# A decoder layer on one core: the passage between two phases rebuilt, two tiles turned through DRAM, a scaling moved to GpSimd

**Trace summary.** One profiled execution on the slowest core, in us unless ns is written; L12 is line 12 of the kernel. 1 busy time (PEld: TensorE's weight loads), 2 busy tenths in 40 slices (PEclk: granted clock), 3 DMA queues, 4 the chain that ended last, 5 costly groups with the idle time before them and its releaser, 6 DMA issues.

```text
span 632.3 us, 11887 instructions
## 1 busy us (share of the span) xinstructions
PE 611.9 (97%) x4401; PEld 386.7 (61%) x4401; DVE 436.3 (69%) x776; ACT 221.2 (35%) x438; POOL 330.6 (52%) x337
## 2 busy tenths in 40 slices
PE   5999999999999999999799999999999999999996
PEld 4776787768867787667655464455654555544444
DVE  4868866886778777887987855678456775565434
ACT  6344331343034312467425611157201472113310
POOL 4179675869576965847743232442324521346333
PEclk9999999999999999999799999999999999999999
DMA  6703312321215114342082145420453000520001
GB/s 204 196 19 102 101 35 100 116 83 45 104 27 168 37 65 120 101 114 56 24 187 40 19 67 101 133 50 14 67 102 122 28 0 1 100 66 34 0 1 66
DMA packets 96927, 47.63 MB, mean 75 GB/s; under 512 B 71808, under 2 KB 80768, under 8 KB 96896
## 3 DMA queue, kind: packets, MB, share of 16 engines
q1 hardware_dynamic: 95696, 46.69, 27.9%
q10 hardware_dynamic: 1200, 0.53, 0.3%
HBM read 35.68 MB, written 11.53 MB: 75 GB/s over the span
## 4 chain that ended last, share of the span: by engine, by line
PE 87%; DVE 4%; ACT 3%; POOL 3%; DMA 1%; issue 1%; SPq 0%; POOLq 0%; DVEq 0%; ACTq 0%
PE bank L881 25%; PE bank L1442 13%; PE bank L895 13%; PE bank L796 8%; PE bank L1453 7%; PE bank L1540 6%; PE bank L1402 3%; PE bank L1478 2%; PE bank L1407 2%; PE bank L811 1%; PE bank L1462 1%; DMA xy<-in_x_dram 1%; PE bank L1423 1%; PE bank L1488 1%; PE bank L1505 1%
## 5 line engine op out<-in xcount | busy, mean ns | idle before, releaser
L881 PE MATMUL bank<-x2t_hi,wgu 128*128 128x512 f16 x384 | 145.7, 379 | 0.0
L881 PE MATMUL bank<-x2t_lo,wgu 128*128 128x512 f16 x384 | 145.5, 379 | 0.0
L665 POOL TENSOR_TENSOR fu_lo<-fu,fu_hi 128x512 f16<-128x512 f32 x48 | 56.1, 1169 | 122.1 <-ACT fu_hi L756 122.0
L895 PE MATMUL bank<-wdn,fu_hi 128*128 128x512 bf16 (+1 forms) x204 | 73.5, 367 | 0.0
L895 PE MATMUL bank<-wdn,fu_lo 128*128 128x512 bf16 (+1 forms) x204 | 73.5, 366 | 0.0
L1280 POOL TENSOR_TENSOR rs<-ss_e,neg_half 128x16 f32<-128x16 f32 x16 | 48.5, 3034 | 40.5 <-DVE ss_e L1678 40.5
L762 ACT ACTIVATE th<-bank,tanh_scale 128x512 f32<-128x512 f32 x48 | 32.9, 686 | 103.1 <-PE bank L881 103.0
L881 PEld LDWEIGHTS bank<-x2t_hi,wgu 128*128 128x128 f16 x384 | 37.5, 98 | 47.1 <-issue 3.8
L881 PEld LDWEIGHTS bank<-x2t_lo,wgu 128*128 128x128 f16 x384 | 37.6, 98 | 42.8
L1257 POOL TENSOR_TENSOR raw<-raw,magic 128x512 f32<-128x512 f32 x36 | 50.8, 1411 | 12.6 <-DVE magic L1621 12.6
L1065 DVE SCALAR_TENSOR_TENSOR tu<-th,bank 128x512 f32<-128x512 f32 x48 | 32.7, 681 | 22.6 <-ACT th L762 22.6
(11 more groups left out here) (214 smaller groups left out, 1399.6 us busy)
## 6 DMA issues: line engine op xcount, KB each, us to landing
xy<-in_x_dram SPq DMA_DIRECT2D x32, 256.0 KB, 4.2
x_scratch<-xy SPq DMA_DIRECT2D x16, 256.0 KB, 2.8
x1n<-x_scratch SPq DMA_DIRECT2D x16, 256.0 KB, 3.9
out_dram<-y SPq DMA_DIRECT2D x16, 256.0 KB, 2.0
raw<-in_L_ffn_gate_w_dram SPq DMA_DIRECT2D x12, 256.0 KB, 2.7
raw<-in_L_ffn_up_w_dram SPq DMA_DIRECT2D x12, 256.0 KB, 2.9
raw<-in_L_ffn_down_w_dram SPq DMA_DIRECT2D x12, 256.0 KB, 2.6
x1b<-x_scratch SPq DMA_DIRECT2D x48, 64.0 KB, 2.5
```

Of the source, the lines that this page charges most:

```text
L665: nc.gpsimd.tensor_tensor(fu_lo[:, f, :], fu[:, f % 2, :], fu_hi[:, f, :], ALU.subtract).then_inc(flo_done, 1)
L881: mm = nc.tensor.matmul(bank[first_bank + f % 2][:], wgu[:, w, k, f * P:(f + 1) * P], xt[:, k, :], start=(k + q == 0), stop=(k == K - 1 an ...
L895: mm = nc.tensor.matmul(bank[4 + t % 2 + h][:, cols], fa[:, f, t * P:(t + 1) * P], wdn[:, f, cols], start=(f + q == 0), stop=(f == FT - 1 ...
```

**Old kernel.**

- median of 3 runs: 634.67 us (634.29 to 634.73)
- profiled execution, own time: 634.36 us
- its span: 632.3 us, mean granted TensorE clock 0.989
- TensorE matmul (PE) busy: 611.9 us, 97%
- TensorE weight load (PEld) busy: 386.7 us, 61%
- VectorE (DVE) busy: 436.3 us, 69%
- GpSimd (POOL) busy: 330.6 us, 52%
- ScalarE (ACT) busy: 221.2 us, 35%
- share of the chain of waits: PE 87%, DVE 4%, ACT 3%, POOL 3%, DMA 1%, issue 1%
- DMA, mean over the span: 75 GB/s

**Reference program.**

```python
x = layernorm(x + lightning_attn_block(x))       # 16 heads, chunks of 128, gated, Wq Wk Wv Wo 512x512
query = ctx @ Wq.T + bq                          # 512 x 128 per batch
key = ctx @ Wk.T + bk
attention = softmax(query @ key.T)               # 512 x 512 per batch
x = layernorm(x + x @ attention)
gate = silu((x @ fp8(gate_w)) * gate_scale)      # 512 -> 1536
up = (x @ fp8(up_w)) * up_scale
x = layernorm(x + ((gate * up) @ fp8(down_w)) * down_scale)
```

**Modification.**

- `last_batch` has a new order from the last head group on. The 24 squares are all made by ScalarE in five parts (1, 2, 10, 6 and 5 pieces), each waiting for its own weight tiles; GpSimd made 4 of them before. The outputs of chunks 2 and 3 of phase 1 (`out_ps`) are multiplied before the transposes of x2 tiles 2 and 3, and `norms` comes last. The statistics and the norm of the last four x1 tiles leave the passage (`LAST_X1`) and are done in inner tiles 9 to 12 of batch 0 of phase 2, with their stores.
- For batches 1 to 3 the attention matrix is no longer transposed by TensorE. It is stored to DRAM in 32x32 blocks, loaded with the blocks in transposed places into `tb`, and each block is turned by DVE. x2 already went this way for these batches, and shares `tb` with it now. Batch 0 keeps TensorE's transposes.
- The context of the next batch is turned by DVE in tile 14 of the batch ahead instead of tile 1, and the cross attention steps stand one tile earlier.
- The down weights are multiplied by `back` on GpSimd instead of DVE, still in the 12 inner tiles of batch 0.

```diff
@@ -77,6 +77,9 @@
     x_t = x.rearrange("b (t p) d -> (b t) p d", p=P)
     out_t = out.rearrange("b (t p) d -> (b t) p d", p=P)
     x1_dram = nc.dram_tensor("x1_scratch", (B * C, P, D), F32, kind="Internal").ap()
+    att_dram = nc.dram_tensor("att_scratch", (C, K, J, HD, J, HD), F32, kind="Internal").ap()
+    att_rows = att_dram.rearrange("t k q s r e -> t r s (k q) e")
+    att_cols = att_dram.rearrange("t k q s r e -> t (q s) k (r e)")
...
@@ -313,16 +316,20 @@
                     ("scores", b, g), ("probs", b, g), ("norm_factors", b, g - 1), ("X", "qk_hi"), ("state", b, g), ("X", "qk_lo"),
                     ("prep", b, 4), ("values", b, g, 0), ("values", b, g, 1), ("gate", b, g), ("X", "en", 0, 1),
                     ("turned_back", b, g - 1), ("ot_hi", b, g - 1), ("X", "soft", 0, 1), ("ot_lo", b, g - 1),
-                    ("X", "x1t", 0, 1), ("values", b, g, 2), ("values", b, g, 3), ("gated", b, g),
+                    ("X", "x1t", 0, 1), ("values", b, g, 2), ("values", b, g, 3), ("gated", b, g), ("X", "squares", 0),
                     ("X", "x1t_lo", 0, 1), ("X", "en", 2, 3), ("norm_factors", b, g), ("prep", b, 5), ("out_part", b, 0),
                     ("X", "x1t", 2, 3), ("out_part", b, 1), ("X", "soft", 2, 3), ("X", "x1t_lo", 2, 3),
-                    ("X", "at", 0, 1), ("X", "at", 2, 3), ("out_part", b, 2), ("X", "xm_ps", 0),
-                    ("turned_back", b, g), ("ot_hi", b, g), ("ot_lo", b, g), ("prep", b, 6),
-                    ("out", b, 0), ("X", "squares", 0), ("X", "xm_x2", 0), ("stats", b, 0), ("prep", b, 7), ("prep", b, 8),
-                    ("out", b, 1), ("stats", b, 1), ("norm", b, 0), ("X", "squares", 1), ("X", "xm", 1),
-                    ("X", "squares", 2), ("X", "xm", 2), ("X", "squares", 3), ("X", "xm", 3),
-                    ("out", b, 2), ("stats", b, 2), ("norm", b, 1), ("X", "x2t", 0, 1), ("X", "norms"), ("X", "x2t", 2, 3),
-                    ("out", b, 3), ("X", "scales"), ("stats", b, 3), ("norm", b, 2), ("norm", b, 3)]
+                    ("X", "at", 0, 1), ("X", "at", 2, 3), ("out_part", b, 2), ("X", "xm_ps", 0), ("X", "squares", 1),
+                    ("turned_back", b, g), ("ot_hi", b, g), ("ot_lo", b, g), ("prep", b, 6), ("X", "squares", 2),
+                    ("X", "xm_ps", 1), ("X", "xm_x2", 0), ("X", "next_ctx_turn"), ("X", "xm_x2", 1), ("out", b, 0), ("prep", b, 7),
+                    ("X", "xm_ps", 2), ("X", "xm_x2", 2), ("X", "x2t", 0), ("X", "squares", 3), ("out", b, 1),
+                    ("X", "xm_ps", 3), ("X", "xm_x2", 3), ("X", "x2t", 1), ("X", "squares", 4), ("prep", b, 8),
+                    ("out_ps", b, 2), ("out_ps", b, 3), ("X", "x2t", 2), ("X", "x2t", 3), ("out_y", b, 2), ("out_y", b, 3),
+                    ("X", "norms"), ("X", "scales")]
+
+
+            LAST_X1 = {9: [("stats", 0), ("stats", 1)], 10: [("norm", 0), ("norm", 1), ("stats", 2)],
+                       11: [("norm", 2), ("stats", 3)], 12: [("norm", 3)]}
 
...
@@ -426,40 +436,51 @@
 
 
             SQ = 2 * 3 * K
-            SQ_ACT = 4
-            SQ_ORDER = list(range(FT - 1)) + list(range(FT + 8, 2 * FT)) + list(range(FT - 1, FT + 8))
-            SQ_RAW = FT - 1 + FT - 8
-
-            def share(first, end, quarter):
-                return [first + (end - first) * (quarter + i) // 4 for i in range(2)]
+            SQ_LATE = SQ - 4
+            SQ_PARTS = (0, 1, 3, 13, 19, SQ)
+
 
             def sq_piece(n):
-                n = SQ_ORDER[n]
                 i, f4, k = n // (3 * K), n // K % 3, n % K
-                dst = (fu_hi, fu_lo)[n // FT][:, n % FT, :].bitcast(BF16)
+                if n < FT - 1:
+                    dst = fu_hi[:, n, :].bitcast(BF16)
+                elif n < FT + 7:
+                    m = n - (FT - 1)
+                    dst = x2k[:, m // 2, m % 2 * (D // 2):(m % 2 + 1) * (D // 2)].bitcast(BF16)
+                elif n < SQ_LATE:
+                    dst = att[:, 0, 0:D // 2].bitcast(BF16)
+                else:
+                    dst = fu_lo[:, n - SQ_LATE + FT - 4, :].bitcast(BF16)
                 return dst, wgu[:, i, k, f4 * 512:(f4 + 1) * 512]
 
 
-            CT, QK, AT, XM, X2T = 0, KC, KC + 10, KC + 14, KC + 18
+            CT, QK, AT, XM = 0, KC, KC + 10, KC + 14
 
...
@@ -494,11 +515,11 @@
             def last_tile(i, t):
                 return isinstance(i, int) and i == B - 1 and t == C - 1
 
-            X_STAGES = [[], [("ctx_turn",)], [("ctx",)], [("qk",), ("x1_turn", 0)],
-                        [("en", 0, 1), ("soft", 0, 1), ("x1_turn", 1), ("x1t", 0)], [("x1_turn", 2), ("x1t", 1)],
-                        [("en", 2, 3), ("soft", 2, 3), ("x1_turn", 3), ("x1t", 2)], [("at", 0, 1), ("x1t", 3)], [("at", 2, 3)],
+            X_STAGES = [[("ctx",)], [], [("qk",), ("x1_turn", 0)], [("en", 0, 1), ("soft", 0, 1), ("x1_turn", 1), ("x1t", 0)],
+                        [("en", 2, 3), ("soft", 2, 3), ("x1_turn", 2), ("x1t", 1)], [("x1_turn", 3), ("x1t", 2)],
+                        [("at_turn", 0), ("at_turn", 1), ("at", 0, 1), ("x1t", 3)], [("at_turn", 2), ("at_turn", 3), ("at", 2, 3)], [],
                         [("xm", 0)], [("xm", 1)], [("xm", 2), ("xm", 3)], [("x2_turn", 0), ("x2_turn", 1), ("x2t", 0, 1)],
-                        [("x2_turn", 2), ("x2_turn", 3), ("x2t", 2, 3)], [], []]
+                        [("x2_turn", 2), ("x2_turn", 3), ("x2t", 2, 3)], [("next_ctx_turn",)], []]
 
...
@@ -531,6 +552,9 @@
                         if i + 1 < B:
                             for st in X_STAGES[f]:
                                 x_stage(i + 1, st)
+                        if i == 0:
+                            for name, t in LAST_X1.get(f, []):
+                                stage(name, B - 1, t)
                 tail(B - 1, 0)
...
@@ -581,21 +605,34 @@
 
                 def load_x1(b):
                     for t in range(C):
-                        sp.wait_ge(xp_done, xp_read(b - 1, XM + t))
+                        sp.wait_ge(xp_done, xp_read(b - 1, xm_use(t)))
                         sp.dma_start(x1n[:, t, :], x1_dram[b * C + t]).then_inc(x1_loaded[t], 16)
 
-                def turn_by_dma(b, t, src, rows, cols, stored, loaded, first=0):
+                def store_blocks(t, src, rows, stored):
                     for r in range(J):
                         sp.dma_start(rows[t, r], src[r * HD:(r + 1) * HD, t, :].rearrange("s (c e) -> s c e", e=HD)
                                      ).then_inc(stored[t], 16)
+
+                def load_blocks(b, t, cols, stored, loaded, first):
                     sp.wait_ge(stored[t], first + 16 * J * b)
                     sp.dma_start(tb[:, :, t * P:(t + 1) * P], cols[t]).then_inc(loaded[t], 16)
 
+                def turn_att(b):
+                    if b > 1:
+                        sp.wait_ge(x2t_done, C * b)
+                    for pair in ((0, 1), (2, 3)):
+                        for m in pair:
+                            sp.wait_ge(att_done, b * C + m + 1)
+                            store_blocks(m, att, att_rows, att_stored)
+                        for m in pair:
+                            load_blocks(b, m, att_cols, att_stored, att_loaded, 16)
+
                 def turn_x2(b, t):
-                    if b > 1 and t == 0:
-                        sp.wait_ge(x2t_done, C * b)
+                    if t == 0:
+                        sp.wait_ge(at_done, C * b)
                     sp.wait_ge(x2_ready, b * C + t + 1)
-                    turn_by_dma(b, t, x2n, x2_rows, x2_cols, x2_stored, x2_loaded)
+                    store_blocks(t, x2n, x2_rows, x2_stored)
+                    load_blocks(b, t, x2_cols, x2_stored, x2_loaded, 0)
 
                 def second_ctx():
                     load_ctx(1)
@@ -604,20 +641,25 @@
                     load_x1(1)
                     load_x1_blocks(1)
 
-                def loop():
-                    sp.wait_ge(x1_ready, B * C)
+                def loop(stage):
+                    sp.wait_ge(wo_ps, 1 + B * C)
                     sp.dma_start(down_b[:], down_s.rearrange("(a n) -> a n", a=1).to_broadcast([P, D])
                                  ).then_inc(down_loaded, 16)
 
-                    for s in x1_stored:
-                        sp.wait_ge(s, 16 + 16 * B)
                     for i in range(B):
+                        if i + 1 < B:
+                            turn_att(i + 1)
                         if i + 2 < B:
                             load_ctx(i + 2)
                             load_x1_blocks(i + 2)
                         if i + 1 < B:
                             for t in range(C):
                                 turn_x2(i + 1, t)
+                                if i == 0 and t == 0:
+                                    stage("norm", B - 1, 0)
+                                    stage("norm", B - 1, 1)
+                                if i == 0 and t >= 2:
+                                    stage("norm", B - 1, t)
...
@@ -644,10 +686,6 @@
```

(99 more changed lines are left out.)

17 lines of the change are left out of this document (10 added, 7 removed).

**Outcome.** The edit saved 1.9% of the run time.

The changed kernel takes 622.47 us (median of 6 runs, 621.94 to 623.07), the kernel before 634.44 us in the same comparison: ratio 0.9814, 95% interval 0.9803 to 0.9826, or 12.0 us less. The profiled execution took 621.94 us, its span is 620.1 us (before: 632.3).

What follows compares the result with a forecast made beforehand. The prediction took TensorE, busy 97% of the span, to bound the kernel. Passage net 6.6, attention transposes 6 and their waits 0.9: 634.7 - 6.6 - 6 - 0.9 = 621.2 us, 8 times in 10 between 616.5 and 627.

Steps and rivals of the forecast that it cites:

- What bound the passage: Between the phases: TensorE waits for GpSimd, busy over 1.9 us in nearly every 2 us with rounding, four squares and norms.
- the relief that the prediction counted on: Between the phases: squares and the last x1 norms leave GpSimd, part of the 8.3 us gain; no size of its own.
- Outputs over the wait: Between the phases: two outputs multiplied during the wait for x2, part of the 8.3 us gain; no size of its own.
- The passage's size: From 304.9 to 319.7 us: 14.8 us holding some 6 us of TensorE work; up to 8.8 us can go, 8.3 taken.
- The late scales: Start of phase 2: 8.5 us from last norm matmul to first fused tile, about 6.8 us covered; gives back 1.7 us.
- The attention through DRAM: Batches 1 to 3: 48 of 64 attention transposes leave TensorE, 6.5 us, counted as 6 with overlap; no path cost expected.
- The waits of 0.9 us: At TensorE's attention transposes: waits of 1.1 us mostly go, counted as 0.9 us gained.
- The feared way to slower: Batches 1 to 3: DVE held for attention blocks, TensorE stands some 6 us each, clock falls; about 640 us; slower: 0.04.

**Why the prediction was right, and where its reasons were not.**

The forecast was 621.2 us, 616.5 to 627 us, faster; measured were 622.47 us. Direction, size and range hold. One reason was wrong, and three terms were off and cancelled in part.

**What bound the passage: wrong engine.** The passage is the stretch between the two phases, where the last head group of phase 1 is mixed with the first cross attention; x1 and x2 are the rows after the first and the second layer norm, and a row's low part is what the rounded high part leaves of it. The prediction read that TensorE waits for GpSimd there, since GpSimd was busy over 1.9 us in nearly every 2 us and the chain of waits ran through it, and it credited the gain to squares and norms leaving GpSimd. The main cause of the measured gain is another: **VectorE's list, which it works through in order.** In the kernel before, GpSimd had the factor of the norm (one over the standard deviation) of the first x2 tile ready at 299.15 us. VectorE used it at 306.20 us, behind the rounding of the last weights, an output sum, an x1 tile's statistics and norm and the second x2 sum, and TensorE stood still for that tile until 306.77 us:

```profile
298.59 0.56 POOL L637 TENSOR_TENSOR rstd<-ve,neg_half 128x1 f32<-128x1 f32 x1
...
306.20 0.52 DVE L956 TENSOR_SCALAR x2n<-x2n,mv,rstd 128x512 f32<-128x512 f32 x1
...
306.77 0.66 PE L811 MATMUL bank<-ident,x2n 128*128 128x128 f32 x4 [1.50 <-DVE x2n L956]
```

In the changed kernel this tile is normalised at 299.42 us, because the x2 work stands ahead of those steps. VectorE's other late item, the low parts of the last x2 tiles, stood behind an x1 tile and scale operations and ended at 318.68 us; now they end at 311.46. With VectorE's old order ahead of the x2 sums put back into the changed kernel (squares still on ScalarE, two outputs still over the wait) it took 629.8 us instead of 622.5: the first x2 tile was normalised at 305.98 us, though GpSimd's factor was ready at 298.27, TensorE waited 5.4 us for it and then had a granted clock of 0.50, and the first gate matmul started at 319.14 us instead of 312.18; before the change it was 319.67. All engines follow one list, so that edit also put TensorE's fourth product of x1 and attention behind the wait, where the kernel before did not have it: the 7.35 us are what this order costs in the new list, not exactly what it cost in the old one.

**GpSimd's own share.** With all squares taken off GpSimd in the kernel before, nothing else changed, it took 634.2 us as before: a ratio of 0.9997 (0.9988 to 1.0007). So the relief that the prediction counted on is worth nothing by itself. That isn't to say that GpSimd was idle on the path: the second wait of TensorE in the kernel before, 2.3 us, was for an x2 tile whose factor GpSimd gave 2.1 us after its statistics (308.40 and 306.28 us), a square of 1.04 us among its work in between. Without the squares VectorE's operations fell beside GpSimd's rounding and grew, and the second x2 sum started at 305.99 us instead of 304.62. Both engines were nearly full (from 296 to 312 us VectorE was busy 14.29 and GpSimd 15.31 of 16 us), so the busier one was taken, and the chain followed it. Four squares put back on GpSimd in the changed kernel cost 1.8 us (624.3), so most of the 12 us does not hang on them.

**The list had more than one such place.** Three edits of the kernel before left the first gate matmul where it was: the last output product of phase 1 moved into the wait (319.89 us), squares on ScalarE (319.28), and, with these squares, the last rounding step moved from ahead of the x2 sums to behind the first two x2 transposes (319.32). The times were 636.3, 634.2 and 635.4 us. In each, VectorE's last low parts of x2 ended at 319.1 to 319.7 us, just ahead of that matmul. None of the three took work out of VectorE's list ahead of these low parts. TensorE only stood still in one longer stretch, 4.39 us with the output moved and 3.56 with the rounding step moved; in the first the clock was 0.50 from 316 to 324 us, and the kernel 2 us slower.

**Outputs over the wait: right, but not by itself.** In the changed kernel, with the x2 transposes ahead of the two outputs again, the time was 625.95 us, 3.5 us more. In the kernel before the same idea, for one output, made it slower. The pieces do not add up: 3.5 us for this order, 1.8 for four squares put back on GpSimd, 6.6 for the x1 norms put back (629.05 us) and 7.35 for VectorE's order are more than the 12 us in all. That each of them uses up the same slack is the likely reading; no run took two of them back at once.

**The passage's size: mis-sized by 0.8 us.** From the 14.8 us between 304.9 and 319.7 us, the prediction took 6 us as TensorE's work and 8.3 us as gain. The first gate matmul came 7.5 us earlier, and the passage now shows no wait of TensorE from the first attention product on. So that is all there was: 16 transposes, 12 output matmuls and the norm matmuls, which alone take 2.4 us (309.78 to 312.18), make 6.9 us and not 6.

**The late scales: mis-sized by 1.5 us.** The prediction estimated 8.5 us from the last norm matmul to the first fused tile, against the 6.8 us that two inner tiles cover, and took off 1.7. It took 6.94 us, and TensorE's third inner tile was 0.24 us late.

**The attention through DRAM: 6 us forecast, 3.0 measured.** With the attention turned by TensorE again the changed kernel took 625.47 us. The forecast took the busy time of the group, 8.7 us for 64 transposes or 0.136 us each. They were worth 1.71 us a batch by the traces, 0.107 us each, so about 5.1 us for 48. Against that stand a wait of 0.5 us in batch 0's tiles, which only the kernels with the trip have, and a last output store that lands 1.1 us later. That leaves 3.5 us; the spans of the two traced executions differ by 3.4, the medians by 3.0. The waits of 0.9 us at these transposes did go, but with the steps' earlier places: the kernel that turns attention on TensorE again has none of them either.

**The feared way to slower** (VectorE held until the blocks are back from DRAM, 6 us a batch) did not come. None of VectorE's 12 turns of attention tiles had to wait for its blocks, and in batch 0's tiles TensorE waited 0.5 us once for a fused tile.

That the total came within 1.3 us of the forecast is in part luck: the attention came out 3.0 and the passage 0.8 us below what was counted, and the late scales cost 1.5 us less. By the stretches of the two traces the sum is 0.16 - 7.65 - 2.42 - 1.71 - 1.72 + 1.14 = -12.2 us, as the spans have it. What share each of VectorE's moved steps has was not separated, and no run gave the kernel before VectorE's new order alone.

**What to carry to other kernels.**

When two engines are both nearly full ahead of a wait, the chain names only the one that happened to come last; look at what the other one does with the producer's input. Here the second x2 product had lain ready for over 5 us before VectorE took it up, and GpSimd's factor for 7 us before VectorE used it. Where every engine follows one list, write down for each engine when an item's input is ready and when it is taken: the largest such delay on the way to the next phase's first matmul is the one to try first. Then look at the last item that the next phase needs, here the low parts of x2. A step that is moved but still stands ahead of that item has gained nothing, and a single repair that is worth nothing doesn't acquit its place.

**What the hardware showed that was not expected.**

**The last store.** In the five traces of kernels that move attention through DRAM (127,376 packets on the main queue in the changed kernel) the slowest of the 16 output stores took 3.2 us to land; in the five that don't (95,696 packets before) 2.1. It is the very last one, and it ends the span. The DMA view of the last 4.1 us of the changed kernel, and of the last 3.3 us of the kernel before:

```profile
q1 hardware_dynamic: 288, 0.52, 34.6%
q14 instruction: 1, 0.01, 0.5%
...
out_dram<-y SPq DMA_DIRECT2D x1, 256.0 KB, 3.2
```

```profile
q1 hardware_dynamic: 288, 0.52, 42.6%
...
out_dram<-y SPq DMA_DIRECT2D x1, 256.0 KB, 2.1
```

A packet of the queue that the profile calls instruction falls into these last microseconds in all five kernels with the trip and in none of the others. The Trainium skill ("DMA: Bandwidth & Descriptors", section "Queues, rings and completion order") has row 14 of the queues as the runtime's own, for refills among others. That this packet delays the store was not tested; the trip's extra packets are a rival that no run separates from it.

**VectorE and GpSimd stretch each other.** The same mask operation of VectorE took 0.41 us with GpSimd idle and 1.54 us when it started just behind a GpSimd operation. From the kernel before with its squares on ScalarE:

```profile
293.81 0.41 DVE L1613 TENSOR_SCALAR magic<-raw 128x512 uint32<-128x512 uint32 x1
...
300.03 1.29 POOL L1252 TENSOR_TENSOR raw<-raw,magic 128x512 f32<-128x512 f32 x1
300.07 1.54 DVE L1613 TENSOR_SCALAR magic<-raw 128x512 uint32<-128x512 uint32 x1
```

The Trainium skill ("SBUF — State Buffer", section "Who interferes with whom") says that some VectorE operations and GpSimd take one port pair in turns, and that the later one blocks. The trace agrees here: VectorE's operation ends 0.29 us behind GpSimd's, so the profile counts the blocked time as busy. So GpSimd's load does reach VectorE's list, by some tenths to one microsecond an operation. It even reaches operations of 128x12, 0.17 us long alone: beside two roundings of 1.28 us on GpSimd, two of them took 1.19 and 1.12 us when the last rounding step was moved ahead of the scales. Which operations meet depends on the order, so a step taken off GpSimd can cost VectorE time elsewhere, as it did when the squares went.
